# Decoder step: index counting issued behind each comparison, and small operations moved between engines in the first microseconds

## The edit

TensorE no longer waits for all comparisons at its start: it waits for one chunk and issues the matmuls of that chunk, the two "up" chunks first. The masks are computed by ScalarE with Sign in place of VectorE's minimum with 1, and ScalarE copies the row of counts four operations later. GpSimd negates the rates and scales the router weights, in place of VectorE. VectorE copies the first half of the transposed x before it normalises the second half. TensorE issues the first projection ahead of the first transposes of the second half.

```diff
+            def negate_rates():
+                pool.wait_ge(s["a_exp"], 1)
+                pool.tensor_scalar(a_neg[:, :, :], a_neg[:, :, :], -1.0, None, ALU.mult).then_inc(s["routing"], 1)
+
+            def scale_router():
+                pool.wait_ge(s["ld_small"], 48)
+                for k in range(KD):
+                    pool.tensor_scalar(w_route[:, k, :], w_router[:, k, :], cols[:, 3 + k:4 + k], None, ALU.mult).then_inc(s["routing"], 1)
...
             scale_gate_weights()
+            scale_router()
+            negate_rates()
...
+            def masks():
+                act.wait_ge(s["spread_psum"], 2)
+                counts = ps[:, 2:4, :].rearrange("p a b -> p (a b)")
+                nc.scalar.activation(down_mask, counts[:, 0:FF], ACT.Sign).then_inc(s["spread_done"], 1)
+                nc.scalar.activation(up_mask[:, :], counts[:, FF:FF + D], ACT.Sign).then_inc(s["spread_done"], 1)
...
             take_x(0)
+            masks()
             take_in(0, 0)
-            take_counts()
             take_in(1, 0)
             take_in(2, 0)
             take_x(1)
             take_in(3, 0)
+            take_counts()
             convolved(0, 0)
...
             norm_x(0)
-            negate_rates()
+            take_x(0)
             norm_x(1)
-            take_x(0)
-            masks()
             take_x(1)
-            scale_router()
             convolve(0)
...
             pe.wait_ge(s["tables"], 3)
-            pe.wait_ge(s["compared"], KD + FCH)
...
             def count_indices():
-                count_in_rows(ps[:, 2, 0:HALF], 0, down_equal, FCH)
-                count_in_rows(ps[:, 3, 0:FF - HALF], HALF, down_equal, FCH).then_inc(s["spread_psum"], 1)
-                count_in_rows(ps[:, 3, FF - HALF:FF - HALF + D], 0, up_equal, KD).then_inc(s["spread_psum"], 1)
+                for c in range(KD):
+                    pe.wait_ge(s["compared"], c + 1)
+                    nc.tensor.matmul(ps[:, 3, FF - HALF:FF - HALF + D], ones16[:, :], up_equal[:, c, :], start=(c == 0), stop=(c == KD - 1))
+                for c in range(FCH):
+                    rows = rows_of(c, FCH)
+                    pe.wait_ge(s["compared"], KD + c + 1)
+                    nc.tensor.matmul(ps[:, 2, 0:HALF], ones16[0:rows, :], down_equal[0:rows, c, 0:HALF], start=(c == 0), stop=(c == FCH - 1))
+                    ins = nc.tensor.matmul(ps[:, 3, 0:FF - HALF], ones16[0:rows, :], down_equal[0:rows, c, HALF:FF], start=(c == 0), stop=(c == FCH - 1))
+                ins.then_inc(s["spread_psum"], 2)
...
             transpose_x(0, 1)
+            project_in(0, 0)
             transpose_x(1, 0)
-            project_in(0, 0)
             project_in(1, 0)
```

More of the change, by code:

```diff
@@ L267, in tap_added @@
             return TAPS * sum(map(len, CONV_TURNS[:turn])) + k * len(parts) + parts.index((c, half)) + 1
-        ROUTER_READY, RATES_READY, ROUTING_TAKEN = 3, 1, 4
-        X_TAKEN, COUNTS_TAKEN = (1, 3), 2
+        ROUTER_READY, RATES_READY, ROUTING_TAKEN = 2, 3, 4
+        X_TAKEN, COUNTS_TAKEN = (1, 2), 3
         K_BANKS = {3: (4, 5), 4: (4, 5), 5: (4, 5), 6: (2, 3)}
@@ L588, in decay_rates @@
                 nc.scalar.activation(a_neg[:, :, :], lane[:, :, LANE_AT["a_log"]:LANE_AT["a_log"] + NS], ACT.Exp).then_inc(s["a_exp"], 1)
+            def masks():
[3 more added lines that the diff above has]
+                nc.scalar.activation(up_mask[:, :], counts[:, FF:FF + D], ACT.Sign).then_inc(s["spread_done"], 1)
             def take_counts():
-                act.wait_ge(s["spread_done"], 2)
+                act.wait_ge(s["spread_psum"], 2)
                 nc.scalar.activation(count_row, ps[0:1, 2:4, :].rearrange("p a b -> p (a b)")[:, 0:FF + D], ACT.Identity).then_inc(s["hs_act"], 1)
@@ L1092, in take_x @@
                 nc.vector.tensor_copy(hT[:, 0, halves[half]], ps[:, 0, :]).then_inc(s["hsT"], 1)
[L1094 to L1108, removed]
             def convolve(turn):
@@ L1749, in _ @@
             pe.wait_ge(s["tables"], 3)
-            pe.wait_ge(s["compared"], KD + FCH)
             def rows_of(c, chunks):
                 return REST if chunks == FCH and c == WHOLE else P
[L1755 to L1760, removed]
-            def count_indices():
-                count_in_rows(ps[:, 2, 0:HALF], 0, down_equal, FCH)
-                count_in_rows(ps[:, 3, 0:FF - HALF], HALF, down_equal, FCH).then_inc(s["spread_psum"], 1)
-                count_in_rows(ps[:, 3, FF - HALF:FF - HALF + D], 0, up_equal, KD).then_inc(s["spread_psum"], 1)
+            def count_indices():
+                for c in range(KD):
[7 more added lines that the diff above has]
+                ins.then_inc(s["spread_psum"], 2)
             def transpose_x(half, k):
```

## What the kernel has to compute

```python
hs = rmsnorm(hidden_states, ln_in_w)
xz = hs @ in_proj_w.T
x, z = jnp.split(xz, 2, axis=-1)
xc = silu(causal_conv(x, conv_w) + conv_b)          # cut
...
A = -jnp.exp(A_log)
...
hs = rmsnorm(residual, ln_ff_w)
logits = flat @ router_w.T
...
# feed-forward block, twice with other index lists
xr = (x / scale)[:, idx]
Wr = W[:, idx]
y = qx * scale_x @ (qw * w_scale).T * scale
```

## Where the time went without the edit

| | before |
|---|---|
| time, median of 3 (us) | 634.9 (634.47 to 635.46) |
| span of the profiled execution (us) | 633.6 |
| TensorE matmul busy | 586.3 us, 93% |
| VectorE busy | 468.6 us, 74% |
| ScalarE busy | 386.8 us, 61% |
| GpSimd busy | 299.3 us, 47% |
| share of TensorE in the chain that ended last | 70% |

### Its profile

The page is one execution under the profiler, slowest core; times in us unless marked ns, Lnnn a source line. Parts: engine busy times, 40 slices in busy tenths (PEclk is TensorE's granted clock), DMA queues, the critical chain, the costliest instruction groups (busy, mean ns, idle before and its releaser), DMA issues.

```text
span 633.6 us, 10935 instructions
## 1 busy us (share of the span) xinstructions
PE 586.3 (93%) x3641; PEld 443.9 (70%) x3641; DVE 468.6 (74%) x793; ACT 386.8 (61%) x880; POOL 299.3 (47%) x239
## 2 busy tenths in 40 slices
PE   4999689998999999999999999999999999998874
PEld 2653579887998888597779779778855555665542
DVE  6989999999999976534553543563655789998885
ACT  4689899999999956522232231321746665687543
POOL 6032599999999991123232334344112232225101
PEclk9999899999999999999999999999999999999898
DMA  8001552121121008334441441411700000000002
GB/s 286 2 1 38 168 221 61 51 61 57 51 64 55 34 17 322 109 141 171 171 150 55 171 170 34 171 43 28 274 1 1 1 2 0 1 1 1 2 0 67
DMA packets 18261, 51.50 MB, mean 81 GB/s; under 512 B 3842, under 2 KB 9603, under 8 KB 16548
## 3 DMA queue, kind: packets, MB, share of 16 engines
q1 hardware_dynamic: 15172, 41.43, 19.0%
q0 software_dynamic: 2752, 7.34, 4.0%
q10 hardware_dynamic: 288, 2.10, 0.9%
HBM read 46.21 MB, written 4.66 MB: 80 GB/s over the span
## 4 chain that ended last, share of the span: by engine, by line
PE 70%; ACT 12%; DVE 9%; issue 5%; DMA 2%; POOL 0%; POOLq 0%; DVEq 0%; ACTq 0%
PE ps L2177 11%; PE ps L2250 8%; ACT arena L672 7%; PE ps L2185 6%; PE ps L2239 4%; PE ps L2271 4%; ACT arena L687 3%; PE ps L1960 3%; PE ps L1945 3%; PE ps L1994 2%; PE ps L2200 2%; PE ps L1786 2%; PE ps L2117 2%; PE ps L1795 2%; PE ps L1947 2%
## 5 line engine op out<-in xcount | busy, mean ns | idle before, releaser
L449 POOL TENSOR_TENSOR arena<-arena 128x1024 f32<-128x1024 f32 x63 | 147.3, 2391 | 3.4 <-DVE arena L1305 3.1
L1305 DVE TENSOR_TENSOR_SCAN arena<-arena,ps 128x1024 f32<-128x1024 f32 x64 | 143.4, 2279 | 4.0 <-ACT arena L672 0.9
L672 ACT ACTIVATE arena<-arena,a_neg 128x510 f32<-128x510 f32 x128 | 84.6, 709 | 1.9 <-DVE arena L1305 1.7
L2177 PEld LDWEIGHTS ps<-arena 128*128 128x128 f32 x660 | 75.4, 192 | 3.4 <-issue 3.1
L2177 PE MATMUL ps<-arena 128*128 128x128 f32 x660 | 77.0, 276 | 0.0
L1945 PE MATMUL ps<-ident,arena 128*128 128x128 f32 x384 | 64.7, 278 | 9.9 <-ACT arena L683 8.5
L1960 PE MATMUL ps<-ident,arena 128*128 128x128 f32 x512 | 67.3, 273 | 2.5 <-DVE arena L1314 1.8
L882 ACT ACTIVATE arena<-ps 128x256 f32<-128x256 f32 x45 | 17.3, 384 | 82.5 <-PE ps L2177 82.5
L687 ACT ACTIVATE arena<-arena,b_tok 128x512 f32<-128x512 f32 x96 | 64.8, 709 | 0.0
L1960 PEld LDWEIGHTS ps<-ident,arena 128*128 128x128 f32 x512 | 57.8, 141 | 4.1 <-DVE arena L1314 1.3
L2250 PE MATMUL ps<-arena 128*128 128x512 f32 x128 | 58.2, 595 | 0.0
(11 more groups left out here) (313 smaller groups left out, 1143.6 us busy)
## 6 DMA issues: line engine op xcount, KB each, us to landing
arena<-in_w_moe SPq DMA_DIRECT2D x8, 2176.0 KB, 9.0
arena<-c_dram SPq DMA_DIRECT2D x32, 256.0 KB, 3.2
arena<-in_w_o ACTq DMA_DIRECT2D x1, 2048.0 KB, 13.1
arena<-in_w_qT SPq DMA_DIRECT2D x1, 2048.0 KB, 11.5
arena<-moe_out SPq DMA_DIRECT2D x8, 256.0 KB, 4.7
arena<-in_w_q SPq DMA_DIRECT2D x1, 2048.0 KB, 10.2
x<-in_x SPq DMA_DIRECT2D x2, 512.0 KB, 4.5
arena<-in_w_in SPq DMA_DIRECT2D x2, 512.0 KB, 5.6
```

Source lines behind the costliest of these rows:

```text
L449: pool.tensor_tensor(in_chunks(hC[unit % 3]), in_chunks(h[unit % 3]), c_bc[:, m % C_BUFS, :].unsqueeze(1).to_broadcast([P, 2, HALF]), ALU. ...
L672: ins = nc.scalar.activation(dA_b[:, unit % 2, 2 * k:2 * k + 2, 1:], dt_b[:, c, 2 * half:2 * half + 2, 1:], ACT.Exp, scale=a_neg[:, c, n:n ...
L1305: nc.vector.tensor_tensor_scan(h[unit % 3], dA[:, k, :], ps[:, 2 * k:2 * k + 2, :].rearrange("p a b -> p (a b)"), 0.0, ALU.mult, ALU.add). ...
L2177: ins = nc.tensor.matmul(ps[:, bank, c * P:(c + 1) * P], w13[:, k, chunk * P:(chunk + 1) * P], xT[:, k, :], start=(k == 0), stop=(k == KD ...
```

## Expected

The prediction took TensorE's chain to set the end in the first 40 us: earlier counting, transposes and projections end the second projection 2.7 us sooner, so 634.9 - 2.7 = 632.2 us, between 631.0 and 634.0.

## Measured

About level: a run takes 0.48% less time than it did.

The changed kernel took 632.96 us (median of 7 runs, 630.85 to 634.21), the kernel before 635.46 us (7 runs, 634.47 to 637.47). The ratio to the kernel before is 0.9952, with a 95% interval of 0.9935 to 0.9969: about 3.0 us faster, between 2.0 and 4.1. The two medians lie 2.5 us apart; the ratio is taken over all runs and is not that of the medians. The profiled spans are 633.6 us before and 631.6 us after.

A forecast was written before the change was run, and what follows sets the result against it.

The forecast's parts named there:

- Two terms of the sum: In the sum 634.9 - 2.7 = 632.2 us: transposes ending near 10.0 us, and one projection taking 1.72 us.
- the counting keeps up with the comparisons: TensorE's head: 704 columns compare in 0.53 us, count in about 0.6; counting ends about 8.4 us, not 12.0.
- the transposes are done near 10.0 us: TensorE's first transposes wait for the last normalised tile at 9.43 us; they end near 10.0, not 12.89.
- the first projection starts near 10.7 and the second ends at 14.6: After ScalarE's 0.60 us copy; projections of 1.72 us, a four-tile transpose of 0.44; second end 14.6, not 17.35.
- all that follows moves as a block: Twenty matmuls run back to back as before; scan, experts and attention follow by semaphores, shifted by TensorE's gain, 2.7 us.
- ScalarE's masks, 1.3 us, fit under the first projection: Masks on ScalarE, about 1.3 us, run under the first projection; a function table load would delay only the first copy.
- The work taken off VectorE: Negation and router scaling leave VectorE and aren't needed soon from GpSimd; no size given in the sum.
- the strongest rival: Late convolution start on ScalarE, and loads or lower clock at the scan: 636.4 us; chance of slower 0.04.
- the 2.7 forecast: Gain in us at the end of the second projection, 14.6 in place of 17.35, passed on to the whole kernel.

## Afterwards

### Why the prediction was right

632.2 us was forecast, in a range of 631.0 to 634.0; 632.96 us was measured. The direction and the mechanism held. Two terms of the sum were too small: the first transposes ended 0.46 us later than forecast, and the first projection took 0.24 us longer.

The main cause: before the change TensorE stood still until 7.9 us, when the last comparison was done, and counted after that until 12.0. Now it counts while VectorE compares and is done at 9.0, and it has a projection to do at once, because that projection no longer stands behind transposes that need the second half of x. The second projection ends at 15.36 us in place of 17.35. Neither part pays by itself. With the counting moved forward alone the kernel took 636.29 us (635.88 before, no gain). With everything but the early counting it took 635.63 us, a gain of 0.4 us by ratio that noise can explain. With both parts, and the small operations left on VectorE, it took 633.98 us, a ratio of 0.9962 where the whole change has 0.9952. Of the two reorderings only TensorE's was undone by itself; what VectorE's earlier copy is worth alone was not tried.

- Forecast: the counting keeps up with the comparisons and ends at 8.4 us. It ended at 9.0 in the profile. A chunk of 704 columns took 0.59 us to count and 0.53 us to compare, so the pace was right. But the last comparison ended at 7.98 us in that execution and not at 7.77, and its matmuls started 0.27 us behind it and took 0.76 us from the first start to the last end. This cost nothing behind it, as the last normalised tile came only at 9.64.
- Forecast: the transposes are done near 10.0 us, held by the last normalised tile. This is the larger of the two mis-sized terms. They were done at 10.46. Of the 0.46 us, 0.21 is a later x (VectorE normalised from 8.51 us, before from 8.30), as x itself landed later (ScalarE's first square at 5.10 us, 4.89 before). The other 0.25 is the first transpose of the last normalised tile. The tile was ready at 9.64, and this transpose was done at 10.02 (10.46 less the 0.44 of the four behind it): 0.38 us, where the forecast left 0.13 (10.0 less 0.44, less 9.43). The forecast took the pace of transposes that follow each other, 0.11 us each (0.87 for eight), for the time of one that starts after a wait. The trace of the kernel before had shown the difference: four transposes took 0.63 us after a wait and 0.44 behind other matmuls.
- Forecast: the first projection starts near 10.7 and the second ends at 14.6. They were at 11.25 and 15.36. The 0.46 us are handed on, the copy between transposes and projection cost 0.1 more than forecast, and the first four matmuls took 1.96 us in place of 1.72. This is the second mis-sized term, and of the same kind: 1.72 us is the pace of matmuls behind other matmuls, and here they started after a wait. Together this leaves 1.98 us of gain between the two profiled executions in place of 2.7.
- Forecast: all that follows moves as a block. It did: 1.98 us at 16 us, 1.98 at the start of the scan, 2.06 at 588 us.
- Forecast: ScalarE's masks, 1.3 us, fit under the first projection. They took 1.12 us and ended at 12.0 us, while the projection ran until 13.2; there was no table load. The work taken off VectorE was said to be no part of the sum, and with it put back TensorE's chain was the same to 0.05 us until 70 us.
- Forecast as the strongest rival: a late convolution, the loads, or a lower clock at the scan give it all back. The convolution started 2.07 us earlier (14.29 against 16.36) and no stretch behind it gave anything back.

The gain is 3.0 us by ratio, 2.5 by the medians of seven runs each, and 2.0 between the two profiles. The forecast was subtracted from a median of three runs, 634.9 us, against 635.46 for seven; that 632.96 lies as near to 632.2 is in part luck of these medians. Part of a difference between single executions is TensorE's clock. At a mean granted clock of 0.994 the changed kernel took 630.85 and 630.88 us and the kernel before 633.74 and 633.80, which is 2.9 us at equal clock, near the 2.7 forecast; these are two runs each, and taken at different times. Why the two profiled executions, both at 0.988, lie only 2.0 us apart is not settled; at 0.987 to 0.989 the kernel before took anything from 634.65 to 637.10 us.

What the prediction did not see is what the order protects. It let the first projection start right behind ScalarE's copy, and gave the new order of VectorE and TensorE, which alone makes this possible, no term and no clock. With the first projection put back behind the second half's transposes, the kernel took 634.46 us. By waits this should cost about 1.2 us: the first projection started at 13.10 us, and 3.44 us for the eight matmuls would have ended the second at 16.54, against 15.36. In the profiled execution, which took 636.90 us, it cost 3.8 (the second projection ended at 19.15 us), because TensorE had little to do from 10.5 to 13.1 us and then ran eight matmuls in 6.05 us in place of 3.44, at a granted clock of 0.50. With the early counting alone TensorE stood still for 2.8 us in the profiled execution and the eight took 5.82 us; with ten unread matmuls put into that pause they took 3.44 again and the kernel 635.00 us. The granted clock, averaged over all runs of each kernel, points the same way: 0.988 in the kernel before, 0.984 with the early counting alone, 0.989 with the pause filled. In the changed kernel the pause is 0.8 us, the clock stays up in the profile, and the seven runs had 0.990.

### What to carry to other kernels

When work is moved forward out of an engine's head, look at what that engine waits for next: the early counting paid only once the next instructions no longer stood behind data that came later. And ask how long TensorE then stands still, as a pause can cost its own length and slower matmuls behind it; in one profiled execution here a pause of 2.8 us cost 2.4 us more on eight matmuls. In the sum of a forecast, give the first matmuls after a wait their whole length and not the pace of a running stream: here this was 0.2 us for a group of four, twice. A load named in the chain of waits is not yet the bound: see whether another input came within a few tenths of a microsecond of it.

### What the runs showed of the hardware

- TensorE's clock fell within a pause of 2.8 us, and in another kernel at about 11.4 us, after a wait of 0.7 us, in a stretch from 10.5 to 13.1 us in which only single transposes ran between waits: in both, the granted clock fell to 0.50, which is 1.2 GHz, and TensorE worked at that level until after 19 us in the first case and after 18 in the second. A pause of 0.8 us left it at 1.00. Executions of one kernel differ in this: with the first projection put back, four of twelve runs had a mean granted clock of 0.979 to 0.982 and took 636.45 to 638.73 us, and the others had 0.987 or more and took 633.48 to 634.73. The Trainium skill (TensorE: Matmul & The Clock Gate, Part 1: The HAM clock gate) says that throttled is the resting state and that activity releases it, between these two levels; by that rule, the traces agree.
- The granted clock reads 1.00 from the start of every profile, and yet the counting ran at half pace: a chunk of 704 bf16 columns took 0.59 us, while 512 bf16 columns took 0.216 us each in the filler (ten in 2.16 us), at which pace 704 would take 0.30. Until the first change of level the pace of the matmuls tells the level better than the column does. The Trainium skill (same page, Seeing it yourself) warns that clock events in a trace are not always reliable; this case agrees.
- The moment at which the clock first rose was not the same in each kernel: before, the fourteen counting matmuls took 4.09 us, in the kernel with all but the early counting 4.56, and its transposes ran at half pace as well (1.72 us for eight, 0.87 before). What set that moment was not tried.
- Four fp32 transposes took 0.63 us when they started after a wait and 0.44 us behind other matmuls; four fp32 matmuls of 512 columns took 1.96 us after a wait and 1.72 us behind others. In all four cases the granted clock was 1.00.
